# Degree columns turned inside the first projection, and six routed parts instead of five

## What was changed

Degrees. Each tile's `h1` matmuls in `project(0)` are followed by two matmuls that turn the counts of two tiles, 12 tiles behind the newest counts, into two columns beside `h1` in the same bank; ScalarE copies them to `dinv`. The last 12 columns are turned when all counting is done. `degrees` keeps only the `+ 1`, the square root and the reciprocal. TensorE's program of `project(0)` is written out step by step instead of being a loop. `strays0` (skipped where there are no strays, as here) is moved ahead of `project(0)`.

Parts. 24, 22, 20, 14, 12 and 8 tiles instead of 24, 22, 20, 18 and 16: slot tiles 56, 52, 48, 36, 32, 24 (248) instead of 56, 52, 48, 44, 40 (240), with the steps at which they are routed, scattered and put through the experts moved accordingly.

```diff
-ROUTED_AT = [31, 53, 73, 91, 107]
-SCATTERED_AT = [34, 56, 76, 94]
-EXPERTS_AT = [42, 64, 83, 101, 116]
+ROUTED_AT = [31, 53, 73, 87, 99, 107]
+SCATTERED_AT = [34, 56, 76, 90, 102]
+EXPERTS_AT = [42, 64, 83, 99, 111, 122]
-PART_TILES = [24, 22, 20, 18, 16]
+PART_TILES = [24, 22, 20, 14, 12, 8]
...
+    def in_order(self, stages, tiles, ring):
+
+        for k in range(tiles + max(lag for lag, _ in stages)):
+            for lag, stage in stages:
+                if 0 <= k - lag < tiles:
+                    stage(k - lag, (k - lag) % ring, (k - lag) // ring)
...
+        RX, LATE = 8, 6
...
             @block.tensor
             def _(pe):
+                def degree(out, tile):
+                    return nc.tensor.matmul(out, self.aggT[0:1, ds(tile * P, P)], self.ones[0:1, 0:1], start=True,
+                                            stop=True)
...
+                    if not part and (not isinstance(n, int) or n > 1):
+                        pe.wait_ge(s["deg"], n - 1)
                     for k in range(2):
                         mm = nc.tensor.matmul(hbank[par][0:P, 0:F], xnT[par][:, k, :], self.gW1[:, k, :],
                                               start=(k == 0), stop=(k == 1))
+                    if not part and live(n, LATE, NT):
+                        for b in range(2):
+                            mm = degree(hbank[par][0:P, F + b:F + b + 1], (n - LATE) * 2 + b)
                     mm.then_inc(s["h"], 1)
 
-                self.pipeline(pe, ([] if part else [(0, counts)]) + [(1, turned), (2, h1)], NT, RX)
+                if part:
+                    self.pipeline(pe, [(1, turned), (2, h1)], NT, RX)
+                else:
+                    self.in_order([(0, counts), (1, turned), (2, h1)], NT, RX)
                 if not part:
                     for n in tails:
                         counts(n, n % 2, n // 2)
+                    pe.wait_ge(s["added"], self.NW + 1)
+                    pe.wait_ge(s["deg"], NT)
+                    pe.wait_ge(s["h1"], NT)
+                    for b in range(2 * LATE):
+                        mm = degree(hbank[0][0:P, b:b + 1], (NT - LATE) * 2 + b)
+                    mm.then_inc(s["h"], 1)
...
                     act.wait_ge(s["h"], n + 1)
+                    if live(n, LATE, NT):
+                        nc.scalar.activation(self.dinv[:, ds((n - LATE) * 2, 2)], hbank[par][0:P, F:F + 2],
+                                             ACT.Copy).then_inc(s["deg"], 1)
+                    else:
+                        act.sem_inc(s["deg"], 1)
                     nc.scalar.activation(self.nodes1[0:P, ds(n * F, F)], hbank[par][0:P, 0:F], ACT.Copy).then_inc(s["h1"], 1)
...
+                if not part:
+                    act.wait_ge(s["h"], NT + 1)
+                    nc.scalar.activation(self.dinv[:, (NT - LATE) * 2:NT * 2], hbank[0][0:P, 0:2 * LATE],
+                                         ACT.Copy).then_inc(s["deg"], 1)
+                    act.wait_ge(s["deg"], NT + 1)
...
     def degrees(self):
-            @block.tensor
-            def _(pe):
-                for n in range(NT):
-                    mm = nc.tensor.matmul(out[:, n:n + 1], self.aggT[0:1, n * P:(n + 1) * P], self.ones[0:1, 0:1],
-                                          start=True, stop=True)
-                mm.then_inc(turned, 1)
...
-                dve.wait_ge(turned, 1)
-                nc.vector.tensor_scalar(self.dinv[:, :], out, 1.0, None, ALU.add).then_inc(made, 1)
+                nc.vector.tensor_scalar(self.dinv[:, :], self.dinv[:, :], 1.0, None, ALU.add).then_inc(made, 1)
...
         k.setup()
         k.end_phase()
+        k.strays("strays0", None)
         k.project(0)
-        k.strays("strays0", None)
         k.degrees()
```

More of the change, by code:

```diff
@@ L426, in project @@
             "stats", "var", "ln", "rstd", "scaled", "shift", "kept", "xn", "xn_turned", "xnT", "h", "h1", "hot", "counted",
-            "added", "cleared", "early")}
-        RX = 8
+            "added", "cleared", "early", "deg")}
+        RX, LATE = 8, 6
+        assert 2 * LATE >= LAG + 6
         x_in = [self.sem(f"p1_{part}_x_in{b}") for b in range(RX // 2)]
@@ L642, in _ @@
                 act.wait_ge(s["h1"], NT)
+                if not part:
[3 more added lines that the diff above has]
+                    act.wait_ge(s["deg"], NT + 1)
     def degrees(self):
         nc, NT = self.nc, self.NT
-        turned, made = self.sem("degrees_turned"), self.sem("dinv_made")
-        out = self.bank[4][0:P, 0:NT]
-        with nc.Block() as block:
-            @block.tensor
-            def _(pe):
-                for n in range(NT):
-                    mm = nc.tensor.matmul(out[:, n:n + 1], self.aggT[0:1, n * P:(n + 1) * P], self.ones[0:1, 0:1],
-                                          start=True, stop=True)
-                mm.then_inc(turned, 1)
+        made = self.sem("dinv_made")
+        with self.nc.Block() as block:
             @block.scalar
@@ L815, in strays @@
         NQ = NT // 4
-        hot_flat, dst = (self.onehot[b][:, :, :].rearrange("p a b -> p (a b)") for b in range(2))
+        hot_flat, dst = self.onehot[0][:, :, :].rearrange("p a b -> p (a b)"), self.work
         take = self.carve(hot_flat)
```

## What the kernel has to compute

```python
xn = layernorm(x)
# GNN: two graph convolutions, 256 -> 128 -> 256
def gcn_conv(x, W, b, src, dst):
    h = x @ W
    deg = segment_sum(1, d)            # d, s: the edges and one self loop per node
    dinv = rsqrt(deg)
    return segment_sum(h[s] * dinv[s] * dinv[d], d) + b
g = gcn_conv(relu(gcn_conv(xn, W1, b1)), W2, b2)
# mixer: linear attention and an MLP over all nodes
m = mix(xn)
x = x + g + m
# feed-forward: each node adds the outputs of its 2 best of 8 experts (256 -> 512 -> 256)
gate = layernorm(x) @ Wg + bg
x = x + sum over the 2 best e of (gelu(layernorm(x) @ W1[e] + b1[e]) @ W2[e] + b2[e])
```

## Where the time went without the edit

| | us |
|---|---|
| median of three runs | 5245.34 (5243.2 to 5246.44) |
| profiled execution: its own time | 5236.66 |
| profiled execution: span | 5234.9 |
| PE busy | 3710.1 (71%) |
| DVE busy | 1861.4 (36%) |
| ACT busy | 1458.9 (28%) |
| POOL busy | 3746.0 (72%) |
| mean granted TensorE clock | 0.742 of full |

### Its profile

One profiled execution on the slowest core, in us unless ns is written; L12 is line 12 of the kernel. 1 busy time (PEld: TensorE's weight loads), 2 busy tenths in 40 slices (PEclk: granted clock), 3 DMA queues, 4 the chain that ended last, 5 costly groups with the idle time before them and its releaser, 6 DMA issues.

```text
span 5234.9 us, 67269 instructions
## 1 busy us (share of the span) xinstructions
PE 3710.1 (71%) x20512; PEld 3203.6 (61%) x20512; DVE 1861.4 (36%) x5406; ACT 1458.9 (28%) x3646; POOL 3746.0 (72%) x4146
## 2 busy tenths in 40 slices
PE   5767887666666676666577764488768868877894
PEld 4646776555555555555456543378658767766784
DVE  7542222444444444443344422122212312311443
ACT  2251111222222222222222200044324423423331
POOL 2137777777777777777777777777777777777677
PEclk8858888666666666666676655589869878977997
DMA  3153333333333333332333323366646655655886
GB/s 91 46 152 101 106 104 93 84 90 85 91 87 88 87 89 87 88 87 75 111 87 94 85 73 90 95 184 189 187 114 193 192 152 172 197 164 159 222 217 181
DMA packets 490701, 639.86 MB, mean 122 GB/s; under 512 B 130760, under 2 KB 400431, under 8 KB 489999
## 3 DMA queue, kind: packets, MB, share of 16 engines
q1 hardware_dynamic: 332684, 365.92, 23.5%
q0 software_dynamic: 157696, 269.98, 20.2%
HBM read 470.37 MB, written 164.69 MB: 121 GB/s over the span
## 4 chain that ended last, share of the span: by engine, by line
POOL 34%; issue 11%; PE 4%; DMA 2%; DVE 0%; ACT 0%; SPq 0%; DVEq 0%; POOLq 0%; ACTq 0%
POOL gathered_rows L708 28%; POOL expert_in_rows L1719 4%; POOL onehot L2003 2%; PE bank L1852 2%; PE bank L1837 2%; DMA onehot<-expert_out_rows,slots 0%; DMA gathered_rows<-g_table,idx 0%; DMA work<-xm_rows 0%; DMA expert_in_rows<-work,slots 0%; SPq L86 0%; PE bank L727 0%; ACT aggT L1890 0%; DMA expert_out_rows<-aggT 0%; PE bank L1870 0%; ACT L1890 0%
## 5 line engine op out<-in xcount | busy, mean ns | idle before, releaser
L708 POOL DMA_INDIRECT gathered_rows<-g_table,idx x3328 | 3157.3, 949 | 1024.0 <-issue 1012.4
L727 PE MATMUL bank<-onehot,gathered_rows 128*128 128x80 f32 x6656 | 1586.1, 348 | 1199.9 <-DMA gathered_rows<-g_table,idx 1186.7
L727 PEld LDWEIGHTS bank<-onehot,gathered_rows 128*128 128x128 f32 x6656 | 1278.6, 246 | 1561.5 <-DMA gathered_rows<-g_table,idx 1008.7
L771 DVE TENSOR_TENSOR aggT<-aggT,bank 128x80 f32 x416 | 99.1, 238 | 1232.4 <-PE bank L727 1223.5
L1837 PE MATMUL bank<-nodes,aggT 128*125 x1920 | 481.9, 396 | 12.1 <-ACT aggT L1890 6.9
L1837 PEld LDWEIGHTS bank<-nodes,aggT 128*125 128x125 f32 x1920 | 357.8, 197 | 62.0 <-issue 15.9
L1890 ACT ACTIVATE aggT<-bank,work 128x125 f32<-128x125 f32 x960 | 271.0, 368 | 357.3 <-PE bank L1852 296.0
L2003 POOL DMA_INDIRECT onehot<-expert_out_rows,slots x200 | 253.6, 1268 | 82.9 <-issue 56.0
L748 DVE TENSOR_TENSOR onehot<-bank,dstT 128x1280 f32<-128x1280 f32 x208 | 308.5, 1483 | 0.1
L1852 PE MATMUL bank<-work,nodes 128*128 128x125 f32 x1920 | 278.4, 306 | 30.7 <-ACT aggT L1890 30.7
L1852 PE MATMUL bank<-work,aggT 128*128 128x125 f32 x1920 | 279.7, 307 | 28.4 <-ACT aggT L1890 27.9
(11 more groups left out here) (190 smaller groups left out, 4797.7 us busy)
## 6 DMA issues: line engine op xcount, KB each, us to landing
gathered_rows<-g_table,idx POOLq DMA_INDIRECT x3328, 2.5
aggT<-in_ffn_W SPq DMA_DIRECT2D x97, 512.0 KB
nodes<-in_ffn_W SPq DMA_DIRECT2D x88, 512.0 KB
expert_in_rows<-zeros SPq DMA_DIRECT2D x120, 250.0 KB
work<-expert_in_rows SPq DMA_DIRECT2D x120, 224.0 KB
expert_out_rows<-aggT SPq DMA_DIRECT2D x120, 224.0 KB
xnT_tiles<-gathered_rows SPq DMA_DIRECT2D x100, 125.0 KB, 2.1
more<-xnT_tiles SPq DMA_DIRECT2D x100, 125.0 KB
```

The lines of the kernel that those rows point to most:

```text
L708: nc.gpsimd.indirect_dma_start(self.rows[:, k, :], None, table, bass.IndirectOffsetOnAxis(ap=idx[par][:, e:e + 1], axis=0)).then_inc(got[k ...
L727: mm = nc.tensor.matmul(window[w][:, 0:SPAN], self.rows[:, k, :], onehot[par][:, e, :], start=(e % WIN == 0), stop=(e % WIN == WIN - 1))
```

## On the chip

The kernel now needs 0.88% less time.

| | before | after |
|---|---|---|
| median, us | 5245.89 (5243.2 to 5246.69, 4 runs) | 5198.88 (5197.91 to 5201.07, 4 runs) |
| profiled execution, its own time, us | 5236.66 | 5198.38 |
| span of the profiled execution, us | 5234.9 | 5195.6 |

The ratio is 0.9912, 95% interval 0.9895 to 0.9929: 47 us faster, beside a forecast of 5203 us.

The account below looks back on a forecast made before the run. It took lone TensorE degree matmuls between barriers as the cost in the first place and GpSimd as pace-setter in the second. Sum: 5245 - 35 (degrees) - 7 (parts) = 5203 us, range 5184 to 5226.

Parts of the forecast that it names:

- All 42.1 us of lone degree matmuls go, 12 columns come back at 5 us at most: Between two barriers: TensorE's separate 42.1 us vanish; 24 of 200 instructions return after the last count, 5 us at most.
- 88 columns beside the projection cost TensorE about 0.5 us a tile and the stage 2 us at most: Counting and projection stage: four instructions per 3.2 us tile leave TensorE below VectorE; 2 us allowed, including extra ScalarE copies.
- Net 35 us for the degrees: Degree phase and projection together: 35 us saved after the returned columns and the stage allowance.
- Two more pairs of tiles scattered before the last gather cost GpSimd 12 us: Before the last gather: GpSimd scatters 44 pairs instead of 42, four instructions a pair, adding about 12 us.
- The drain loses 19 us: After the last gather: the drain shortens by 19 us, implied by 7 us net gain despite 12 us added earlier.
- Only 4 pairs then wait for the last expert tile, up to 27 us: End of the drain: 4 pairs instead of 8 wait, saving up to 27 us, limited by GpSimd's own sum.
- Two more expert tiles in the drain, 8 us for TensorE: Drain: about 77 expert tiles instead of 75, some 4 us each, adding 8 us on TensorE.
- the second part of the change: Scatters before the last gather and the drain, where GpSimd sets the pace: taken as -7 us altogether.
- The strongest case for the other side: Eight added expert tiles +32 us, earlier scatters +12, counting stretched 7, outweighing the degrees' 37: 5259 us; slower given 0.02.

## Looking back

### Why the forecast was nearly right, and where its terms were off

The main cause of the 47 us is that 42.1 us of one-row TensorE matmuls, which ran alone between two barriers at a granted clock of 0.50, now run in TensorE's idle time beside the counting and the projection. With this part of the change alone the kernel took 5208.3 us, 37.6 us less than before. With the same code but all columns turned after the counting it took 5246.7 us, the time of before (ratio 1.0001, 0.9991 to 1.0010), and the 200 matmuls took 42.2 us again. The other 9.3 us come from the parts (six routed parts with a last one of 8 tiles, instead of five with a last one of 16): with them alone the kernel took 5236.6 us. The two add up to the whole, within intervals of 28 to 44 us and 4 to 14 us. Below, the drain is the time from the last row gather to the end; the traces of before and of four more kernels with its parts give its spread.

The steps of the forecast in turn:

- **All 42.1 us of lone degree matmuls go, 12 columns come back at 5 us at most.** Right. The 24 matmuls left behind the counting take 5.20 us.
- **88 columns beside the projection cost TensorE about 0.5 us a tile and the stage 2 us at most.** Right. The stretch from 150 to 200 us, 15.5 tiles of 3.22 us, shows TensorE busy 41.9 us instead of 34.7, 0.46 us a tile, at full clock, and VectorE at 43.2 us as before. From the first to the last one-hot compare of the counting, the stage takes 166.9 us instead of 168.0. Written twice, the columns filled TensorE to 48.3 of 50 us and moved the first row gather by 3.5 us only; written four times, by 99 us (one run each).
- **Net 35 us for the degrees.** Measured 37.6 us in time, 38.2 us at the first row gather. The 2 us allowed for the stage were not needed.
- **Two more pairs of tiles scattered before the last gather cost GpSimd 12 us.** Over-sized by a miscount: 43 pairs instead of 42 are issued ahead of the last gather, since the 44th follows it in the same step. Four instructions at 1.2 us and 0.3 us of issue make 6 us. The stretch from the first to the last gather took 4447.5 and 4450.3 us in the two kernels with a last part of 8 tiles and 4436.8 to 4446.5 us in the six others, 5 us more by the means, with a spread of 10 us among kernels that scatter the same number of pairs there.
- **The drain loses 19 us (the 7 us of net gain over the 12 us).** Nearly right. It took 397.0 us, and 396.2 us with the parts alone, where the five kernels with the old parts took 409.3 to 416.0 us, 412.9 in the mean: 16 us. Against the trace of before alone, the second shortest of the five, it is 12.5 us. But it was made up otherwise: only four scatters fewer are issued there (6 us), not eight (13 us), since the drain still holds 28. GpSimd's waits for others fell from 43.1 us to 32.5 us, and its 200 combine gathers took 3.7 us longer in sum (253.6 to 257.3).
- **Only 4 pairs then wait for the last expert tile, up to 27 us.** Right in kind and size. From the last expert matmul to the end it takes 37.0 us, and 37.2 with the parts alone, against 63.9 to 67.3 with the old parts. With six parts of which the last still has 16 tiles, the same 248 slot tiles, it is 66.0 us and the kernel takes 5211.0 us, 12 us more than the change: so the short last part makes the gain, not the number of parts.
- **Two more expert tiles in the drain, 8 us for TensorE.** Two more is right (80 instead of 78; the forecast had 77 and 75), the price a little under-sized. From the last row gather to the last expert matmul it takes 360.0 and 359.0 us with the new parts, and 342.8 to 351.6 us, 347.3 in the mean, with the old: 12 us. All of it is time in which TensorE is busy (319.9 and 323.3 us against a mean of 309.5), not waits: its idle time there is 38 us in both means. With the last part left at 16 tiles the same two tiles end at 352.9 us, hardly apart from the spread of the old parts. Why the short parts cost some 4 us of busy time more than the two tiles' 8 us stays open. These tiles limit the gain: GpSimd, which had waited for buffers, now stands 13.75 us for the last expert output.

So the second part of the change came to 9.3 us where 7 were forecast. By the stretches it is 5 us lost before the last gather and 16 us won in the drain, 11 us in all. The forecast's 12 and 19 us were both too big and of opposite sign, and its 7 us were set by judgement and do not follow from the terms beside them, so that they came out so near is partly luck. The strongest case for the other side, that eight more expert tiles hold the drain for 32 us, fell because six of the eight run beside row gathers that GpSimd sets the pace of; only two run in the drain.

### What to carry to other kernels

Work that stands alone between barriers on one engine can win back nearly its whole duration where it fits into that engine's idle time elsewhere (here 37.6 of 42.1 us); read the room there (here 34.7 of 50 us busy) and the cost at that stage's own clock, and leave some of it, as past the limit the loss can be larger than the arithmetic says. Where work is cut into parts that each wait for all of a stage, the last part's size sets the tail behind the last producer, and the fixed cost of a further part (here eight slot tiles) matters only as far as it lands where its engine is the limit. Both shares are best measured apart: here a whole of 47 us was 37.6 and 9.3.

### What the runs showed of the hardware

A TensorE that is busy without a gap by the records can still be at the low level of its clock. The 200 matmul instructions that turn a row of 125 counts into a column, alone, were busy 10.00 of 10 us at a granted clock of 0.50 (1.2 GHz); TensorE had stood idle for 3.7 us before them, but the clock was still at 0.50 at the end of their 42.1 us. In the kernel that wrote each of the 88 columns beside the projection four times, the stage, in which TensorE was busy 5.00 of 5 us, went between 1.00 and 0.50 several times, with 81 matmuls in 5 us at the one level and 45 at the other. The first row gather behind it came 99.3 us later, where 38 us were worked out at full clock. What TensorE did before the clock fell was a larger share of these tiny matmuls in an otherwise unchanged stage; with the columns written once or twice the granted clock was 1.00 throughout 100 to 200 us. The Trainium skill's page "TensorE: Matmul & The Clock Gate", section "Part 1: The HAM clock gate", says that "the default state is throttled, and activity releases the throttle" and names the same two levels, 1.2 and 2.4 GHz. The traces agree on the two levels; in the stretches above TensorE was at the low one although its records show it busy throughout.
